# Second expert layer of a gated MoE block: three rounded products in place of one fp32 product

### What does this kernel compute?

```python
def _L0_ffn_ref(xt, ...):                     # xt: 1024 tokens x 512, fp32
    ...                                       # router: 2 of 16 experts for each token
    def step(y, p):
        w1, b1, w2, b2, w3, b3, ge = p        # w1, w2: 512x128, w3: 128x512
        h = silu(xt @ w1 + b1) * (xt @ w2 + b2)
        return (y + ge[:, None] * (h @ w3 + b3), None)
    ...                                       # plus a shared expert z
xn = layernorm(x)
s = attn_ref(xn, w_gate, w_up, w_down)        # silu(gate), the smaller half set to 0, times up, then down
x = x + s * silu(ffn_ref(xn, ...))
```

### What was edited?

`w3` and `hT` are each split: a high part rounded to fp32r and a low part, the rest. ScalarE writes `w3_high`, VectorE writes `hT_high` by a second run of the same multiplication, and GpSimd writes both low parts by subtractions, `low_w3(j)` and then `low_hT(j)`. `project_y` waits for the low parts and issues three fp32r products. `hT` now lies in the buffer of `sil`. GpSimd gathers six tiles ahead at first, and then one after each split.

```diff
-            hT = sb("hT", [P, 2, P])
+        hT = sil
+        hT_high = sb("hT_high", [P, 2, P], F32R)
+        hT_low = sb("hT_low", [P, 2, P], F32R)
...
+            def low_w3(j):
+                pool.wait_ge(S["w3_high_ready"], j + 1)
+                pool.tensor_tensor(w3_low[:, j % 2, :], w3[:, j % 2, :], w3_high[:, j % 2, :].bitcast(F32), ALU.subtract
+                                   ).then_inc(S["w3_split"], 1)
+
+            def low_hT(j):
+                pool.wait_ge(S["hT_ready"], j + 1)
+                pool.wait_ge(S["hT_high_ready"], j + 1)
+                pool.tensor_tensor(hT_low[:, j % 2, :], hT[:, j % 2, :], hT_high[:, j % 2, :].bitcast(F32), ALU.subtract
+                                   ).then_inc(S["hT_split"], 1)
+
+            for j in range(6):
+                gather_tokens(j)
             for j in range(FULL):
-                gather_tokens(j)
+                low_w3(j)
+                low_hT(j)
+                if j + 6 < FULL:
+                    gather_tokens(j + 6)
...
+            def high_w3(j, b, loaded):
+                act.wait_ge(w3_loaded[b], loaded)
+                nc.scalar.activation(w3_high[:, b, :], w3[:, b, :], ACT.Copy).then_inc(S["w3_high_ready"], 1)
...
                     silu_h(j, b)
                     if p + 1 < FULL_PAIRS:
                         copy_xgT(j + 2, b)
+                    high_w3(j, b, p * 16 + 16)
                     if p >= 3:
                         high_down(j - 6)
...
                 dve.wait_ge(S["sil_ready"], j + 1)
+                V.scalar_tensor_tensor(hT_high[:, b, :], bank[2 + b][:, P:2 * P], tile_b12[:, 1, column],
+                                       sil[:, b, :], ALU.add, ALU.mult).then_inc(S["hT_high_ready"], 1)
                 V.scalar_tensor_tensor(hT[:, b, :], bank[2 + b][:, P:2 * P], tile_b12[:, 1, column],
                                        sil[:, b, :], ALU.add, ALU.mult).then_inc(S["hT_ready"], 1)
...
-            def project_y(j, b, loaded, emptied):
-                pe.wait_ge(S["hT_ready"], j + 1)
-                pe.wait_ge(w3_loaded[b], loaded)
+            def project_y(j, b, emptied):
+                pe.wait_ge(S["hT_split"], j + 1)
+                pe.wait_ge(S["w3_split"], j + 1)
                 if emptied is not None:
                     pe.wait_ge(S["y_ready"], emptied)
-                TE.matmul(bank[4 + b][:], hT[:, b, :], w3[:, b, 0:H], start=True,
-                          stop=True).then_inc(S["y_psum"], 1)
+                product3(bank[4 + b][:], hT_high[:, b, :], hT_low[:, b, :], w3_high[:, b, :], w3_low[:, b, :], True,
+                         True).then_inc(S["y_psum"], 1)
```

More of the change, by code:

```diff
@@ L112, in gated_block_kernel @@
         rb_all = sb("rb_all", [P, 2, E])
-        xg_more, sdT_high, mix_g, xnT_high = overlay(
-            [("xg_more", [P, 2, H], F32)], [("sdT_high", [P, 2, IC * P], F32R), ("mix_g", [P, 2, H], F32)],
+        xg_more, w3_gap, w3_high, sdT_high, mix_g, xnT_high = overlay(
+            [("xg_more", [P, 2, H], F32), ("w3_gap", [P, H], F32), ("w3_high", [P, 2, H], F32R)], [("sdT_high", [P, 2, IC * P], F32R), ("mix_g", [P, 2, H], F32)],
             [("xnT_high", [P, NT, HC, P], F32R)])
-        w12_more, sdT_low, x_end, xnT_low = overlay([("w12_more", [P, 2, W12], F32)],
+        w12_more, w3_low, sdT_low, x_end, xnT_low = overlay([("w12_more", [P, 2, W12], F32), ("w3_low", [P, 2, H], F32R)],
                                           [("sdT_low", [P, 2, IC * P], F32R), ("x_end", [P, 2, H], F32)],
@@ L242, in gated_block_kernel @@
             w12_loaded0 w12_loaded1 w12_loaded2 w12_loaded3 w3_loaded0 w3_loaded1 xg_loaded0 xg_loaded1 xg_loaded2 xg_loaded3 xgT_psum xgT_ready
-            h_psum sil_ready hT_ready y_psum y_ready y_stored0 y_stored1 all_y_stored y_zero y_zeroed
+            h_psum sil_ready hT_ready hT_high_ready hT_split w3_high_ready w3_split y_psum y_ready y_stored0 y_stored1 all_y_stored y_zero y_zeroed
             up_psum su_ready sdT_psum sdT_high_ready sdT_split down_psum z_psum yk_loaded0 yk_loaded1
@@ L484, in _ @@
                         gather_tokens(FULL + 2 * q + b)
+                    for b in range(2):
+                        low_w3(FULL + 2 * q + b)
+                        low_hT(FULL + 2 * q + b)
             pool.wait_ge(S["all_y_stored"], 1)
@@ L678, in pair @@
                     silu_h(p * 2 + b, b)
+                    high_w3(p * 2 + b, b, p * 16 + 16)
             with act.If(n_extra > 0):
@@ L1273, in _ @@
                     if p >= 1:
-                        project_y(j - 2, b, p * 16, j - 3 if p >= 2 else None)
+                        project_y(j - 2, b, j - 3 if p >= 2 else None)
                     elif b == 1:
@@ L1287, in pair @@
                 for b in range(2):
-                    project_y(p * 2 - 2 + b, b, p * 16, p * 2 - 3 + b)
+                    project_y(p * 2 - 2 + b, b, p * 2 - 3 + b)
                     project_h(p * 2 + b, b, odd * 2 + b, r * 16 + 16)
@@ L1309, in _ @@
             for b in range(2):
-                project_y(n_extra * 2 + (FULL - 2 + b), b, n_extra * 16 + FULL_PAIRS * 16, n_extra * 2 + (FULL - 3 + b))
+                project_y(n_extra * 2 + (FULL - 2 + b), b, n_extra * 2 + (FULL - 3 + b))
             def shared_third(t):
```

### Where does the old version spend its time?

One profiled execution on the slowest core, in us unless ns is written; L12 is line 12 of the kernel. 1 busy time (PEld: TensorE's weight loads), 2 busy tenths in 40 slices (PEclk: granted clock), 3 DMA queues, 4 the chain that ended last, 5 costly groups with the idle time before them and its releaser, 6 DMA issues.

```text
span 303.8 us, 4245 instructions
## 1 busy us (share of the span) xinstructions
PE 290.2 (96%) x1512; PEld 243.4 (80%) x1512; DVE 201.1 (66%) x443; ACT 139.3 (46%) x227; POOL 69.8 (23%) x73
## 2 busy tenths in 40 slices
PE   4799999999999999999999799999999999999994
PEld 4689887888788888888889677788888888888883
DVE  4774188899989997977777996633657522552431
ACT  1567474498495210766677454657813210211100
POOL 5509200077600202000021432300064122202000
PEclk9999999999999999999999999999999999999998
DMA  7929980000460105230023988942255424332110
GB/s 230 358 93 329 377 312 0 0 1 3 142 233 0 42 35 171 110 137 1 0 70 109 342 238 302 292 146 93 105 169 178 141 69 138 80 128 70 69 38 35
DMA packets 20619, 40.90 MB, mean 135 GB/s; under 512 B 3025, under 2 KB 5121, under 8 KB 20594
## 3 DMA queue, kind: packets, MB, share of 16 engines
q1 hardware_dynamic: 17458, 32.15, 30.4%
q0 software_dynamic: 3136, 8.43, 9.4%
HBM read 27.97 MB, written 12.61 MB: 134 GB/s over the span
## 4 chain that ended last, share of the span: by engine, by line
PE 74%; DVE 12%; ACT 8%; DMA 3%; issue 2%; SPq 0%; DVEq 0%; ACTq 0%
PE bank L1144 20%; PE bank L1146 19%; PE bank L1145 19%; ACT act_junk L539 7%; PE bank L1256 6%; PE bank L1265 4%; PE bank L1304 3%; DMA s<-w_gate_t 3%; DVE work L918 2%; DVE top L920 2%; DVE s L983 2%; PE bank L1228 1%; PE bank L1316 1%; DVE s L1002 1%; ACT w_high L531 1%
## 5 line engine op out<-in xcount | busy, mean ns | idle before, releaser
L1144 PE MATMUL bank<-w_high,xnT_high 128*128 128x512 f32 (+2 forms) x192 | 71.9, 374 | 2.5 <-DVE xnT_low L727 1.8
L1146 PE MATMUL bank<-w_high,xnT_low 128*128 128x512 f32 (+2 forms) x192 | 71.5, 372 | 0.0
L1145 PE MATMUL bank<-w_low,xnT_high 128*128 128x512 f32 (+2 forms) x192 | 71.5, 372 | 0.0
L1144 PEld LDWEIGHTS bank<-w_high,xnT_high 128*128 128x128 f32 x192 | 36.0, 188 | 8.9 <-DVE xnT_low L727 2.4
L539 ACT ACTIVATE act_junk<-mag_rows,cur 128x1376 bf16<-128x1376 f32 x25 | 36.1, 1442 | 13.9 <-DVE cur L912 7.7
L1145 PEld LDWEIGHTS bank<-w_low,xnT_high 128*128 128x128 f32 x192 | 36.1, 188 | 5.7
L1146 PEld LDWEIGHTS bank<-w_high,xnT_low 128*128 128x128 f32 x192 | 36.0, 188 | 5.5
L1144 PE MATMUL bank<-w_high,sdT_high 128*128 128x512 f32 (+1 forms) x88 | 35.0, 398 | 0.0
L1146 PE MATMUL bank<-w_high,sdT_low 128*128 128x512 f32 (+1 forms) x88 | 34.8, 395 | 0.0
L1145 PE MATMUL bank<-w_low,sdT_high 128*128 128x512 f32 (+1 forms) x88 | 34.6, 393 | 0.0
L1120 DVE TENSOR_TENSOR y_sb<-mix_g,bank 128x512 f32<-128x512 f32 x8 | 5.5, 687 | 40.6 <-PE bank L1146 39.9
(11 more groups left out here) (208 smaller groups left out, 512.7 us busy)
## 6 DMA issues: line engine op xcount, KB each, us to landing
slot_y<-y_sb SPq DMA_DIRECT2D x1, 4096.0 KB, 17.7
slot_y<-y_sb SPq DMA_DIRECT2D x16, 256.0 KB, 3.3
s<-w_gate_t SPq DMA_DIRECT2D x2, 1024.0 KB, 12.1
xn_rows<-mag_rows SPq DMA_DIRECT2D x1, 2048.0 KB, 8.9
w_raw<-w_up_t SPq DMA_DIRECT2D x2, 1024.0 KB, 6.9
w<-expert_w SPq DMA_DIRECT2D x4, 512.0 KB, 4.7
w_more<-expert_w SPq DMA_DIRECT2D x4, 512.0 KB, 4.5
w_raw<-w_down_t SPq DMA_DIRECT2D x2, 1024.0 KB, 6.7
```

Source lines behind the costliest of these rows:

```text
L1144: TE.matmul(dst, stat_high, mov_high, start=first, stop=False)
L1145: TE.matmul(dst, stat_high, mov_low, start=False, stop=False)
L1146: return TE.matmul(dst, stat_low, mov_high, start=False, stop=last)
```

### How long did it take before?

| | us |
|---|---|
| median of 3 runs | 305.87 (305.2 to 305.91) |
| the profiled execution, whole | 305.54 |
| its span | 303.8 |
| PE busy | 290.2 (96%) |
| DVE busy | 201.1 (66%) |
| ACT busy | 139.3 (46%) |
| POOL busy | 69.8 (23%) |

### What was expected?

VectorE's threshold search was taken to bound the stretch up to 182.9 us, then TensorE back to back; -1.9 + 1.75 + 2.3 + 1.0 + 0.7 = +3.85 us gave 309.7 us, range 306.5 to 313.0.

### What happened to the run time?

The kernel now needs 3.4% more time.

The kernel with the change takes 316.2 us in the median of 4 runs (315.93 to 317.99), the kernel before 305.89 us. The ratio is 1.0337 with a 95% interval of 1.0285 to 1.0389: slower by 3.4%, about 10.3 us. The forecast was slower, at 309.7 us with a range of 306.5 to 313.0; the time lies outside it.

What follows compares the result with a forecast made beforehand.

Steps and rivals of the forecast that it cites:

- The shorter products save 0.16 us a tile: TensorE's y products: three rounded products replace one of 0.86 us; only twelve tiles behind 182.9 us count, -1.9 us.
- Second multiplications on VectorE, +1.75 us: VectorE's threshold search ahead of 182.9 us: five second hT multiplications of 0.35 us each on the path, +1.75 us.
- The change of expert at tile 8, +2.3 us: Before y of tile 8: ScalarE's rounding and both GpSimd subtractions come behind the w3 load's landing, +2.3 us with handovers.
- The last tile, +1.0 us: At the last tile only transposes and one y (1.2 + 0.7) hide silu, rounding and two subtractions (about 2.9): +1.0 us.
- The steady state misses its slack slightly, and VectorE and GpSimd slow each other: 0.7 us together: Steady tiles: h-to-y path about 3.35 us against 3.36 of other TensorE work; missed handovers and mutual slowing add 0.7 us.

### Why the prediction had the side right and the size wrong

The main cause, outright: GpSimd's two subtractions for each tile. Without them the kernel took 308.97 us, with them 316.2, against 305.89 before, so they account for 7.2 of the 10.3 us. In the profiled executions they cost in two places, 4.3 and 3.4 us.

**In VectorE's threshold search: 4.3 us.** From tile 0's h product to the sum of bad took 19.88 us before, 25.57 with the change, and 21.24 without the subtractions. When GpSimd did the subtractions but no product waited for them it still took 25.76 us, and single VectorE operations with two inputs in SBUF went from 0.19 to 1.94 us beside a GpSimd subtraction of 1.27 us. So the two engines holding each other up is enough by itself to make the search this late. In the whole change itself the delay is split: VectorE is blocked for about 1.8 us (L945 2.02 us for 1.65, L953 1.64 for 0.19) and idle for 1.74 and 0.88 us for silu of tiles that TensorE made late, as the first y had waited 3.83 us for a GpSimd subtraction that had itself waited for VectorE. The Trainium skill's page "SBUF — State Buffer", section "SBUF: two separate sides", states an exclusive lock between a GpSimd operation that reads SBUF and a VectorE operation with two SBUF inputs; the 1.94 us bear out that one blocks the other.

**Behind the sum of bad: 3.4 us.** The path from a tile's h to its y is silu, ScalarE's copy of the transposed token rows (xgT), its rounding of w3, GpSimd's subtraction of 128x512 and then that of 128x128. From the sum of bad to the down projection took 34.74 us before, 40.34 with the change, 36.94 without subtractions and 36.90 with the hT subtraction alone. So it is adding the 128x512 subtraction, 1.27 us and up to 1.88 here beside VectorE, that makes this path longer than TensorE's other work. In the steady tiles the path took 3.57 us (tile 12's h ends at 213.83, its y starts at 217.40), and y followed y after 3.08 us where TensorE needs 2.92.

**Beside the subtractions.** The first part is 1.4 us longer without them too, by the second multiplications. Of the 5.6 us behind the sum of bad, 1.2 lie in the one step from y of tile 4 to y of tile 5 (4.36 us for 3.16), where TensorE's granted clock fell to 0.50; without subtractions it fell there as well (4.27). From y of tile 5 to the down projection took 31.33 us before, 35.73 with the change and 32.42 without subtractions: 3.3 us for the subtractions, and 1.1 for the late w3 load less what the shorter products save.

By the forecast the first part would grow by 1.75 us and the second by 1.4 (-1.9 + 2.3 + 1.0), with 0.7 for both; they grew by 5.7 and 5.6. Point by point:

- *The shorter products save 0.16 us a tile.* Right where nothing waits: y follows y after 2.92 us for 3.08. In the whole change this gain vanished in waits, and the 1.9 us that it was to give back did not come: from 208.13 us to 217.40 the steady step was 3.09 us, as before (3.08), and the next, which has no transposes, took 3.06 for 2.65.
- *Second multiplications on VectorE, +1.75 us.* Slightly too large: they start 0.26 us apart, and 5 x 0.26 = 1.3 us; with the subtractions left out the first part was 1.36 us longer than before.
- *The change of expert at tile 8, +2.3 us.* The cause was right: TensorE waited 2.18 us there even without subtractions, since ScalarE stood waiting for the w3 load before it could round. The step into tile 8 was 4.80 us after and 3.44 before, so 1.4 us longer.
- *The last tile, +1.0 us.* About right: TensorE waits 0.80 us for the last subtraction and 0.42 us just before it.
- *The steady state misses its slack slightly, and VectorE and GpSimd slow each other: 0.7 us together.* This is the step that failed. I took two paths that balanced to 0.01 us (3.35 against 3.36) for nearly free, and gave the interaction a guess. The path measured 3.57 us, which fits the subtractions' 1.27 and 0.45 us where I had 1.15 and 0.35; the larger one took up to 0.6 us more where VectorE held it up. The measured terms are 4.3 us in the search, and 3.4 us behind it, of which the tile 8 and last-tile terms above had foreseen a part.
- *TensorE's clock was missing from the sum.* Behind the first y's wait the granted clock was 0.50 (half, 1.2 GHz), and tile 2's h took 3.62 us for 1.95. Winning that loss back did not help: with the idle time filled and the clock at 1.00 in that window, the kernel took 316.97 us and the search ended as late, as other steps of it were then held up. Behind the wait for bad it fell to 0.50 again and y of tile 4 to y of tile 5 took 4.36 us for 3.16. There it probably counts, since the kernel with the subtractions of tiles 6 to 15 alone, where it stayed full, did this step in 2.93 us and the rest in 35.68 for 35.73; but that kernel differed in its first tiles too, and no run tested this fall alone.

### What carries over to other kernels?

Before work is handed to an idle GpSimd, look at what VectorE does beside it: a GpSimd subtraction can stop a two-input VectorE operation for its whole length, so a chain of tiny VectorE steps suffers most (0.19 us became 1.94). A slow engine put in series between two products has to fit, with the copies ahead of it in the queues, into the other work that the fast engine has in between; when both come out equal, count it as lost, not as even. And a filled gap or a saved wait is worth nothing before the step that ends last there has been found: here both routes to a late search took 25.6 to 25.8 us.

### What was not expected of the hardware?

- VectorE and GpSimd hold each other up in both directions, until the other is done: 0.46 us became 1.79 on GpSimd, 0.19 became 1.94 on VectorE. MAX8 and the hT multiplications, which read one tensor in SBUF, kept their 1.59 and 0.35 us beside it. But the first step of `exact_threshold`, which reads one small SBUF tensor, took 1.80 us with the idle time filled and 0.40 with the results unread, for 0.16.
- The small VectorE operations that were held up longest with the results unread (1.92 and 1.94 us), and the one of 1.64 us in the whole change, started while GpSimd issued a gather, and ended with the subtraction behind it. Without the subtractions a gather issue beside the same steps left them at 0.16 to 0.19 us. The gather issue itself can be held up: with the results unread one took 2.14 us beside VectorE's operation on 1376 columns, for 0.96 where nothing holds it up, and in the kernel before two took 2.38 and 2.29 us beside the same operation.
- The fall of the clock did not repeat for the same wait. Two kernels waited 2.49 us for bad after the same tiles; in one the granted clock fell and tile 6's h took 2.99 us, in the other it stayed at 1.00 and h took 1.95. Of four kernels that waited 1.61 to 1.63 us there, two had tile 6's h at 3.04 and 3.08 us and two at 1.95. The Trainium skill, page "TensorE: Matmul & The Clock Gate", section "What's actually happening", says that the number of matmuls at the slow clock varies from run to run; these rows, which are of different kernels, agree only in that the same wait had two outcomes.
